# Loading the second and third node tables slice by slice in a four-layer graph network

**Profiler page.** The page is one execution under the profiler, slowest core; times in us unless marked ns, Lnnn a source line. Parts: engine busy times, 40 slices in busy tenths (PEclk is TensorE's granted clock), DMA queues, the critical chain, the costliest instruction groups (busy, mean ns, idle before and its releaser), DMA issues.

```text
span 3191.6 us, 60095 instructions
## 1 busy us (share of the span) xinstructions
PE 2421.8 (76%) x17774; PEld 1951.0 (61%) x17775; DVE 1531.1 (48%) x3488; ACT 849.1 (27%) x1301; POOL 1404.1 (44%) x1502
## 2 busy tenths in 40 slices
PE   3799999899999943999969994899702077777766
PEld 2677777688688832888858883233201076666654
DVE  5677667533211164333343333788793033333368
ACT  0088888645100042000010000344302000000045
POOL 3522222123000021122214445777777777777775
PEclk9899999999899975999989996899955555555578
DMA  5589999922888716888869996455436354444411
GB/s 155 147 255 292 296 292 292 306 72 68 253 282 283 250 42 198 269 268 266 269 196 284 290 292 183 126 140 136 140 92 181 106 137 105 106 108 107 108 32 29
DMA packets 437653, 594.58 MB, mean 186 GB/s; under 512 B 156263, under 2 KB 286516, under 8 KB 437046
## 3 DMA queue, kind: packets, MB, share of 16 engines
q1 hardware_dynamic: 254379, 386.03, 39.9%
q10 hardware_dynamic: 132995, 132.97, 13.4%
q0 software_dynamic: 50208, 74.70, 9.8%
HBM read 460.05 MB, written 133.83 MB: 186 GB/s over the span
## 4 chain that ended last, share of the span: by engine, by line
PE 41%; POOL 25%; issue 12%; DMA 12%; ACT 4%; DVE 4%; SPq 1%; ACTq 1%; DVEq 0%; POOLq 0%
POOL rows L956 24%; PE ps L1685 22%; DMA slices<-adjacency 3%; PE ps L1565 3%; PE ps L1556 2%; ACT wide L1183 2%; PE ps L1626 2%; ACT slices L1183 2%; DMA x_rows<-yb 2%; PE ps L1751 1%; PE ps L1840 1%; PE ps L1752 1%; DMA adjacency<-wide 1%; DMA rows<-x_rows,src_i 1%; PE ps L1722 1%
## 5 line engine op out<-in xcount | busy, mean ns | idle before, releaser
L956 POOL DMA_INDIRECT rows<-x_rows,src_i x832 | 833.7, 1002 | 255.9 <-issue 248.7
L1685 PE MATMUL ps<-slices,wide 128*128 128x250 f16 x7350 | 827.9, 271 | 43.1 <-DMA slices<-adjacency 43.0
L1685 PEld LDWEIGHTS ps<-slices,wide 128*128 128x128 f16 x7350 | 715.5, 98 | 131.3 <-issue 23.1
L1626 PE MATMUL ps<-sums_b,rows 128*128 128x57 f32 x800 | 195.1, 422 | 232.6 <-DMA rows<-x_rows,src_i 170.5
L1626 PEld LDWEIGHTS ps<-sums_b,rows 128*128 128x128 f32 x800 | 178.2, 328 | 249.2 <-issue 141.5
L991 POOL TENSOR_TENSOR ea_one<-ea,ones 128x64 f32<-128x64 f32 x250 | 125.7, 505 | 413.4 <-DMA ea<-in_edge_attr 374.0
L1565 PE MATMUL ps<-rows,sums_b 128*32 128x128 f32 x2000 | 279.6, 286 | 13.0 <-DMA ea<-in_edge_attr 7.6
L1626 PE MATMUL ps<-sums_b,slices 128*128 128x57 f32 x864 | 205.7, 418 | 72.4 <-DVE sums_b L2347 70.8
L2359 DVE TENSOR_TENSOR wide<-wide,ps 128x57 f32 x416 | 89.2, 214 | 337.3 <-PE ps L1626 308.5
L1565 PEld LDWEIGHTS ps<-rows,sums_b 128*32 128x32 f32 x2000 | 206.5, 114 | 62.5 <-issue 51.2
L1626 PEld LDWEIGHTS ps<-sums_b,slices 128*128 128x128 f32 x864 | 196.2, 332 | 74.0 <-DVE sums_b L2347 70.3
(11 more groups left out here) (388 smaller groups left out, 3545.9 us busy)
## 6 DMA issues: line engine op xcount, KB each, us to landing
slices<-adjacency SPq DMA_DIRECT2D x525, 437.5 KB, 5.4
rows<-in_edge_attr SPq DMA_DIRECT2D x250, 256.0 KB
adjacency<-wide ACTq DMA_DIRECT2D x91, 437.5 KB, 4.1
adjacency<-slices ACTq DMA_DIRECT2D x84, 437.5 KB, 3.7
x_of_edges<-rows SPq DMA_DIRECT2D x108, 256.0 KB, 2.2
slices<-x_of_edges ACTq DMA_DIRECT2D x108, 256.0 KB
rows<-x_rows,src_i POOLq DMA_INDIRECT x832
hT<-src_high ACTq DMA_DIRECT2D x52, 204.0 KB
```

The costliest lines, as they stand in the source:

```text
L956: pool.indirect_dma_start(out=packed[i][:, c, :], out_offset=None, in_=table, in_offset=bass.IndirectOffsetOnAxis(ap=rows_of, axis=0)).the ...
L1626: mm = pe.matmul(ps_a[i][:, width * h:width * (h + 1)], of[:, n, :], weighted[:, i, n, :, :].rearrange("p h w -> p (h w)"), start=(c == 0) ...
L1685: mm = pe.matmul(ps_d[b], high_low[:, part, QS * s + q, :], slices[:, s, PN * q:PN * (q + 1)], start=(s == 0 and q == 0 and part == 0), st ...
```

**Starting point.**

- median of 3 runs: 3206.15 us (3200.6 to 3206.31)
- the profiled execution: 3193.23 us, span 3191.6 us
- TensorE matmul busy: 2421.8 us (76%)
- VectorE busy: 1531.1 us (48%)
- ScalarE busy: 849.1 us (27%)
- GpSimd busy: 1404.1 us (44%)
- first product, second product, third product: 900 to 1125 (tail of it), 1262 to 1612, 1650 to 1945 us
- row pass of layer 1 (d1c): about 1159 to 1234 us

**Task.**

```python
x = _layernorm(x + L0(x, edge_attr_128, src, dst))   # segment_sum of edge features, then a two-layer MLP
x = _layernorm(x + L1(x, edge_index))                # see below
x = _layernorm(x + L2(x, edge_index))                # see below
x = _layernorm(x + L3(x, edge_index, edge_attr_16))  # three-head graph attention

# L1
agg = segment_sum(x[src], dst)
h = relu(_bn(((1.0 + eps) * x + agg) @ W1 + b1))      # batch norm over all nodes
h = _bn(h @ W2 + b2)
return relu(h + x)

# L2 (two mean aggregations)
agg = segment_sum(x[src], dst) / maximum(count, 1)
h = relu(agg @ W1_l + b1 + x @ W1_r)
agg = segment_sum(h[src], dst) / maximum(count, 1)
return agg @ W2_l + b2 + h @ W2_r
```

**Change tried.**

- SyncE: `load_table` becomes `load_slice`. Slices 0 to 5 of the second table are loaded inside d1c's row loop, each ahead of the rows of pair `pairs_of(s) + 2` and behind a wait for the stores of the first `pairs_of(s)` pairs (`pairs_of` is 4, 8, 11, 15, 18, 22, 25); slice 6 follows the loop. The `rcnt` broadcast moves from behind d1c to ahead of pair 2's rows. Each slice of the third table waits for the last use of its slot and for the stores of the rows it covers.
- VectorE: the scan of the counts, their reciprocal and the zeroing of the table's end move ahead of the batch norm of layer 1. The rest of the node lists, the score scale and `uncovered_rows` go behind `low_parts`.
- TensorE: the node lists' small matmuls move into the second product, behind its first block, and write to another PSUM bank (`ps_n`).

```diff
@@ -342,6 +342,7 @@
         ps_x = ps[0][:, 0:HEADS * W]
         ps_xn = ps[0][0:1 + EF, 256:256 + W]
         ps_m = ps[7]
+        ps_n = ps[5]
         ps_g = ps_all[0:QR, 0:4, :].rearrange("p (b c) n -> p b (c n)", b=2)
         ps_o = [ps[4 + s][0:4 * HEADS, :] for s in range(2)]
         ps_s = ps_all[:, 6:8, :].rearrange("p c n -> p (c n)")
@@ -784,16 +785,24 @@
                 for s in range(2):
                     sp.wait_ge(*s_.stored(s, (NP + 1 - s) // 2))
 
-            def load_table(k, a):
+            def load_slice(k, a, s):
 
                 if k > 0:
-                    sp.wait_ge(slice_used, SL * NS * k)
-                for s in range(SL):
-                    full = min((s + 1) * QS * P, N // P * P)
-                    to = table[:, s, 0:full - s * QS * P].rearrange("p (q f) -> p q f", f=P)
-                    sp.dma_start(to, a[s * QS * P:full, :].rearrange("(q r) f -> r q f", r=P)).then_inc(slice_in[s], 16)
-                sp.wait_ge(table_zero, k + 1)
-                sp.dma_start(table[0:N % P, SL - 1, (QS - 1) * P:QS * P], a[N // P * P:N, :]).then_inc(slice_in[SL - 1], 16)
+                    sp.wait_ge(slice_used, SL * (NS * k - 1) + s + 1)
+                full = min((s + 1) * QS * P, N // P * P)
+                to = table[:, s, 0:full - s * QS * P].rearrange("p (q f) -> p q f", f=P)
+                if s == SL - 1:
+                    sp.wait_ge(table_zero, k + 1)
+                sp.dma_start(to, a[s * QS * P:full, :].rearrange("(q r) f -> r q f", r=P)).then_inc(slice_in[s], 16)
+                if s == SL - 1:
+                    sp.dma_start(table[0:N % P, s, (QS - 1) * P:QS * P], a[N // P * P:N, :]).then_inc(slice_in[s], 16)
+
+            def pairs_of(s):
+                return min(NP, -(-(s + 1) * QS * P // PN))
+
+            def stored_first(s_, n):
+                for s in range(2):
+                    sp.wait_ge(*s_.stored(s, (n + 1 - s) // 2))
 
             def load_ea(c, i):
 
@@ -832,26 +841,36 @@
                 sp.wait_ge(adj_stored[n], 16 * SL * ((NP + 1 - n) // 2))
             sp.wait_ge(prep_dve, 9)
             sp.wait_ge(push_zeroed, 16 * 2 * HEADS)
-            load_table(0, x1_d)
+            for s in range(SL):
+                load_slice(0, x1_d, s)
             sp.wait_ge(node_sums, 1 + PIECES)
             sp.dma_start(sums_d, nsum[0:1 + HEADS, 0:N]).then_inc(sums_out, 16)
             load_dense(0, x1_d, d1a, d1a.T)
             sp.wait_ge(sums_out, 16)
             sp.dma_start(cntB[:, :, :], sums_d.rearrange("k (j p) -> j k p", p=TN)).then_inc(sums_in, 16)
-            sp.wait_ge(d1a.done, NP)
-            load_rows(d1c, x1_d)
             sp.wait_ge(node_rc, 1)
             sp.dma_start(rcnt_d.rearrange("(j p) -> j p", p=TN), rcB[:, :]).then_inc(sums_out, 16)
+            sp.wait_ge(d1a.done, NP)
             sp.wait_ge(sums_out, 32)
-            sp.wait_ge(d1c.done, NP)
-            sp.dma_start(rcnt, rcnt_d.unsqueeze(0).to_broadcast([P, N])).then_inc(sums_in, 16)
-            stored(d1c)
-
-            load_table(1, x2_d)
+            for q in range(NP):
+                if q == 2:
+                    sp.wait_ge(d1b.Y, NP)
+                    sp.dma_start(rcnt, rcnt_d.unsqueeze(0).to_broadcast([P, N])).then_inc(sums_in, 16)
+                for s in range(SL - 1):
+                    if q == pairs_of(s) + 2:
+                        stored_first(d1c, pairs_of(s))
+                        load_slice(1, x2_d, s)
+                if q >= 2:
+                    sp.wait_ge(d1c.step, 2 if q == 2 else 7 * q - 13)
+                sp.dma_start(xb[:, q % 2:q % 2 + 1, :, :], tiles_of(x1_d, q)).then_inc(pair_landed[q % 2], 16)
+            for s in range(SL):
+                if pairs_of(s) + 2 >= NP:
+                    stored_first(d1c, pairs_of(s))
+                    load_slice(1, x2_d, s)
             load_dense(1, x2_d, d2a, d2a.done)
-            sp.wait_ge(d2a.done, NP)
-            stored(d2a)
-            load_table(2, z_d)
+            for s in range(SL):
+                stored_first(d2a, pairs_of(s))
+                load_slice(2, z_d, s)
             load_dense(2, q_d, d2b, d2b.h)
 
 
@@ -1805,17 +1824,16 @@
             pairs(pe, layer1c, 4)
 
 
-            pe.wait_ge(prep_dve, NODE_DVE + 1)
-            pe.matmul(ps_m[0:NT, 0:1], tri[:, :], totB[:, :], start=True, stop=True).then_inc(prep_pe, 1)
-            pe.wait_ge(prep_dve, NODE_DVE + 2)
-            for n, a in enumerate((begB[:, :], endB[:, :], *(meanB[:, h, :] for h in range(HEADS)))):
-                mm = pe.transpose(ps_m[0:TN, 64 + n * NT:64 + (n + 1) * NT], a, ident[0:NT, 0:NT])
-            mm.then_inc(prep_pe, 1)
-            pe.wait_ge(prep_dve, NODE_DVE + 3)
-
-
-            pe.wait_ge(prep_dve, NODE_DVE + 4)
-            pe.matmul(ps_m[:, 320:321], ones[:, :], bound[:, 0:1], start=True, stop=True).then_inc(prep_pe, 1)
+            def node_lists():
+
+                pe.wait_ge(prep_dve, NODE_DVE + 1)
+                pe.matmul(ps_n[0:NT, 0:1], tri[:, :], totB[:, :], start=True, stop=True).then_inc(prep_pe, 1)
+                pe.wait_ge(prep_dve, NODE_DVE + 2)
+                for n, a in enumerate((begB[:, :], endB[:, :], *(meanB[:, h, :] for h in range(HEADS)))):
+                    mm = pe.transpose(ps_n[0:TN, 64 + n * NT:64 + (n + 1) * NT], a, ident[0:NT, 0:NT])
+                mm.then_inc(prep_pe, 1)
+                pe.wait_ge(prep_dve, NODE_DVE + 4)
+                pe.matmul(ps_n[:, 320:321], ones[:, :], bound[:, 0:1], start=True, stop=True).then_inc(prep_pe, 1)
 
             missing_groups(missing2_i)
 
@@ -1849,13 +1867,15 @@
                         second2(t - 1, 1 - b)
                 if n == 5:
                     turn_rows(d2a, t, u, b, d2a.xT)
+                if n == 6 and isinstance(t, int) and t == 0:
+                    node_lists()
             dense(1, beside1)
             layer2(NP - 1, 0)
             second2(NP - 1, 0)
             pe.wait_ge(d2a.done, NP)
 
+            scale_products()
             missing_groups(missing2_i)
-            scale_products()
 
             def mean_rows(q, s):
 
@@ -2601,6 +2621,16 @@
                 v.wait_ge(dve_step, step.n)
                 v.tensor_tensor(bns[:, lo:hi, 1], col[:, e:e + hi - lo], bnm[:, lo:hi, 0], ALU.subtract).then_inc(bn_ready, 1)
 
+            table_parts(1)
+            cnt = cntB[:, 0, :]
+            v.wait_ge(sums_in, 16)
+            v.tensor_tensor_scan(endB[:, :], ones[0:NT, 0:TN], cnt, 0.0, ALU.mult, ALU.add).then_inc(dve_step, step.up())
+            v.tensor_scalar(rcB[:, :], cnt, 1.0, None, ALU.max).then_inc(dve_step, step.up())
+            counted = step.n
+            v.wait_ge(dve_step, counted)
+            v.reciprocal(rcB[:, :], rcB[:, :]).then_inc(node_rc, 1)
+            v.wait_ge(node_rc, 1)
+
             norm(0, H1, [bn1[:, m, :, :].rearrange("p q k -> p (q k)") for m in range(H1)], g11, e11)
 
             def stats2(q, u, s, first):
@@ -2650,35 +2680,29 @@
             pairs(v, layer1c)
 
 
-            v.wait_ge(sums_in, 16)
-            cnt = cntB[:, 0, :]
-            v.tensor_tensor_scan(endB[:, :], ones[0:NT, 0:TN], cnt, 0.0, ALU.mult, ALU.add).then_inc(dve_step, step.up())
-            v.tensor_scalar(rcB[:, :], cnt, 1.0, None, ALU.max).then_inc(dve_step, step.up())
-            v.wait_ge(dve_step, step.n)
-            v.tensor_copy(totB[:, :], endB[:, TN - 1:TN]).then_inc(prep_dve, 1)
-            v.reciprocal(rcB[:, :], rcB[:, :]).then_inc(node_rc, 1)
-            v.wait_ge(node_rc, 1)
-            v.tensor_tensor(meanB[:, :, :], cntB[:, 1:1 + HEADS, :], rcB[:, :].unsqueeze(1).to_broadcast([NT, HEADS, TN]),
-                            ALU.mult).then_inc(dve_step, step.up())
-
-            v.tensor_scalar(begB[:, :], cnt, 0.0, float(4 * EP), ALU.is_equal, ALU.mult).then_inc(dve_step, step.up())
-            v.wait_ge(prep_pe, NODE_PE + 1)
-            v.tensor_copy(carB[:, :], ps_m[0:NT, 0:1]).then_inc(dve_step, step.up())
-            v.wait_ge(dve_step, step.n)
-            v.scalar_tensor_tensor(endB[:, :], endB[:, :], carB[:, 0:1], begB[:, :], ALU.add, ALU.add).then_inc(dve_step, step.up())
-            v.wait_ge(dve_step, step.n)
-            v.tensor_tensor(begB[:, :], endB[:, :], cnt, ALU.subtract).then_inc(dve_step, step.up())
-            v.wait_ge(dve_step, step.n)
-            v.tensor_scalar(endB[:, :], endB[:, :], -1.0, None, ALU.add).then_inc(prep_dve, 1)
-            v.wait_ge(prep_pe, NODE_PE + 2)
-            v.tensor_copy(beg_i[:, :], ps_m[0:TN, 64:64 + NT])
-            v.tensor_copy(end_i[:, :], ps_m[0:TN, 64 + NT:64 + 2 * NT])
-            v.tensor_copy(amean[:, :, :], ps_m[0:TN, 64 + 2 * NT:64 + (2 + HEADS) * NT].rearrange("p (h j) -> p j h", h=HEADS)
-                          ).then_inc(prep_dve, 1)
-            v.wait_ge(prep_dve, NODE_DVE + 3)
-
-
-            table_parts(1)
+            low_parts(1)
+
+            def node_lists():
+
+                v.wait_ge(dve_step, counted)
```

(26 more changed lines are left out.)

**After the run.** Slower: a run takes 0.53% more time than it did.

| | before | after |
|---|---|---|
| median of 5 runs | 3201.96 us | 3220.39 us (3215.55 to 3225.39) |
| the profiled execution, span | 3191.6 us | 3218.5 us |
| TensorE matmul busy | 2421.8 us | 2423.5 us |
| VectorE busy | 1531.1 us | 1530.7 us |

The changed kernel is slower: the ratio is 1.0053, 95% interval 1.0039 to 1.0068. The busy times of TensorE and VectorE are within 2 us of before, so the difference is waiting. (The 3206.15 us given for the kernel before ahead of the prediction is the median of the first three of these five runs.)

The account below looks back on a forecast made before the run. The prediction took the row pass, limited by its two store buffers, as the largest term, against two shrinking TensorE gaps. -17 - 9 + 4 + 2 + 4 + 33 = +17 us on 3206.15 us gave 3223 us, range 3197 to 3238.

Parts of the forecast that it names:

- The row pass loses most: Layer 1's row pass: six waits for the store of pair q-3 cost 5.5 us each, +33 us in all.
- Little is caught up after each wait: Layer 1's row pass: stores alternating over two buffers already limit it, so little of each 6 us VectorE stall is recovered.
- strongest other way: Row pass absorbs most stalls, at 1 us each: sum -10 us, 3196 us; the prediction gave faster 0.17.
- The gap ahead of the second product: TensorE idle between layer 1 and second adjacency product: only the last slice follows the last store, -17 us.
- The gap ahead of the third product: At the next table only one slice and one reduction stay behind the last store, -9 us.
- Node lists inside the second product: Second product: the node lists now halt TensorE inside a bound product, +4 us.
- Counts ahead of the first norm: Ahead of the first norm: the count scan and the reciprocal cost VectorE (DVE) 2 us.
- The `rcnt` broadcast ahead of pair 2's rows: Same queue, ahead of pair 2's rows: about 10 us of transfer against 3 us at hand, +4 us.
- The sum: Whole kernel: -17 - 9 + 4 + 2 + 4 + 33 = +17 us.

**Why the prediction was right.**

The prediction was 3223 us, slower, and 3220.39 us were measured. The slower kernel comes from the row pass of layer 1: it took 42.3 us longer, more than the two shorter gaps gave back. The prediction's steps, each against the trace:

- **The row pass loses most (predicted +33 us): the right cause, a little too small.** In this pass SyncE loads the rows of a pair, VectorE norms them, GpSimd stores them. The change makes SyncE wait six times for the store of pair q-3 before it loads pair q. This is the main cause of the slower kernel: with the six waits alone in the loop the pass took 101.6 us and the kernel 3215.5 us; with neither waits nor slices there, 76.3 us and 3190.52 us. So the waits cost 25 us, 4.2 us each. A slice ahead of the delayed rows adds the rest: 113.4 us in the changed kernel against 101.6, 11.8 us, 2 us each. Together that is 37.1 us or 6.2 us for each of the six, where 5.5 was forecast. Within one event the split was off: the prediction took 1.1 us for a slice's issue and 3.2 us for the landing of the rows behind it; at pair 24 the issue took 0.43 us (1270.54 to 1270.97), and over the six events the rows took 4.4 to 6.3 us to land, 5.3 on average (3.9 on average with the waits alone). The 1.1 us was the mean over seven issues in one stretch, and not what a single one takes. VectorE stood 6.4 to 8.9 us at each of the six, 7.8 on average, where 6 were forecast from pair 24 alone.
- **The waits cost so much because nothing was left to hide them.** The pass alternates between two row buffers and two store buffers. In the trace before, pair 24's rows are used at 1228.26, while the step that waits for pair 21's store starts only at 1230.10. A load that waits for that store is late before it is issued. With the waits moved to stores two pairs older and five slices still moving beside the pass, it took 81.8 us and the kernel 3192.04 us (0.9978 of the kernel before, 0.9964 to 0.9993). So it was mainly the age of the store that mattered: with old stores the slices in the pass, their waits included, cost 5.5 us more than none (81.8 against 76.3), where behind late waits they came to 37.1.
- The Trainium skill, on the page "DMA: Bandwidth & Descriptors", section "Anatomy of one DMA — SWDGE (gpsimd) path", says that DMA engines do not wait on semaphores and that a wait is held on the issuing sequencer before dispatch. The trace of the changed kernel agrees: pair 24's rows are issued at 1270.97, only after the wait and the slice, although their buffer had been free since 1263.65, when VectorE's last read of pair 22's rows ended (1263.23 + 0.42). The same page, section "Queues, rings and completion order", says that descriptors on one engine's ring are consumed in ring order. The landings fit that, 5.3 us on average behind a slice against 3.9 without one, but they would also fit transfers that share the engines in some other order.
- **Little is caught up after each wait: right.** The prediction's strongest other way was that the pass absorbs most of the stalls, for 3196 us. VectorE's waits for stores in the pass fell from 18.65 us to 9.43 us, so about 9 us were absorbed, but 50.49 us of waits for rows stood against them.
- **The gap ahead of the second product (predicted -17 us): right.** Only the last slice remains behind the last store: 28.4 us became 10.1 us, -18.2. Not all of it comes from loading early: the `rcnt` broadcast also left this place. Before, it went out at 1238.23, and the first slice, issued at 1238.67, landed for ScalarE at 1251.19, 12.5 us later; at the third table, with no broadcast ahead of it, the first slice took 3.8 us (1626.70 to 1630.45):

  ```profile
  1238.23 0.34 SPq L847 DMA_DIRECT2D wide<-rcnt  x1
  ...
  1251.19 1.04 ACT L1260 ACTIVATE wide<-slices,scale 128x896 f16<-128x896 f32 x1 [20.00 <-DMA slices<-x_rows]
  ...
  1630.45 1.08 DVE L2453 TENSOR_REDUCE tmax<-slices 128x1 f32<-128x896 f32 x1 [5.82 <-DMA slices<-z_rows]
  ```

  From these rows an estimate of the broadcast's part is 8.8 us; no run moved the broadcast alone.
- **The gap ahead of the third product (predicted -9 us): right.** It fell from 35.1 to 25.8 us; with that part alone on the old kernel the time fell by 9.9 us, to 3191.78 us.
- **Node lists inside the second product (predicted +4 us): right.** The product took 356.2 us instead of 352.3. TensorE stood or worked on the lists between its first two blocks for 3.2 us (1302.90 to 1306.08). In the changed kernel and its three variants, all with the lists inside, the product took 356.2 to 357.3 us; in the kernel before and in that kernel with the third table's change alone, 352.3 and 353.4.
- **Counts ahead of the first norm (predicted +2 us): right.** The stretch from the first product to the end of layer 1's second matmul pass grew by 2.3 us.
- **The `rcnt` broadcast ahead of pair 2's rows (predicted +4 us): about right in size.** VectorE waited 3.55 us at pair 2 instead of 0.24; with neither waits nor slices in the pass it took 76.3 us against 71.1, so it cost at most 5.2 us, in which that run's slices beside the last stores have a part. The prediction's two figures for it, about 10 us of transfer against 3 us at hand, don't give 4 but 7: pair 2's rows were issued 5.5 us behind the broadcast (1157.76 to 1163.28) and landed 6.5 us later, so more time was at hand than it counted. That the term came out near is luck in part.
- **The sum (predicted +17 us): near, partly by luck.** The stages up to the third product give +21.0 us in the traces; the medians differ by 18.4 us. The profiled executions differ by 26.9 us in span, of which 4.7 us lie in the third product, whose code is unchanged; its length varies from trace to trace (below), so no part of it is put down to the change. The row pass was taken 5 us too short (+42.3 us against 33 + 4), and the 3223 us stood on 3206.15 us for the kernel before, which five runs put at 3201.96; the two errors offset each other in part.

**What to carry to other kernels.**

In this kernel a wait in the queue that loads both rows and table slices held back all loads behind it. So before loading "as soon as rows are stored" from the queue that also feeds the pass, compare the time at which the awaited store lands with the time at which the next load must be issued, and wait only for stores old enough to have landed (the awaited stores here took 3.8 to 4.2 us from their issue until they had landed). This pass, which its two buffers already limited, had no slack: six waits of 4.2 us cost 25 us, and with the slices ahead of the rows 37 us, more than the 18.2 us that the shorter gap saved. And the early slices were hardly needed: issued behind the last row load, from 1230.66 on, in the pass's last 13 us, they left the gap as short (10.75 against 10.1 us).

**What the runs showed that was not expected.**

The third product, the same code in all kernels, took 293.1 us before, 297.8 us in the changed kernel, 298.3 with the waits alone, 294.3 with the slices two pairs later, 302.5 with neither in the loop and 295.9 with the third table alone. It waits for its adjacency slices (DMA share 0.96 and 0.97 in the two kernels compared), and these six single executions differ there by up to 9 us with no order that follows the edits. How far repeated executions of one kernel differ there isn't shown, since each kernel left one trace. Two profiled executions of these kernels were therefore not compared by their spans alone. The last matmuls of it with neither in the loop, where it had started at 1637.48:

```profile
1932.08 6.18 PE L1699 MATMUL ps<-slices,wide 128*128 128x250 f16 x56
1938.31 1.67 PE L1699 MATMUL ps<-slices,wide 128*128 128x250 f16 x14
```
